# Input rows loaded, normed and projected in seven pieces, with the projections copied out by ScalarE

## What was changed

- The input comes in seven loads of seven tiles, each with its semaphore; the edges are loaded after them, the sources first.
- Statistics, square root and the rest of the norm are done per piece. Those of the first two pieces stand ahead of the table, the others inside its loop: two pieces ahead, VectorE takes the statistics after its fourth copy of a piece.
- The projection is copied from PSUM to the store's buffer by ScalarE, not VectorE. VectorE keeps the copy of the turned tile.
- The positions and masks of the edges, their turning and their copies stand behind the table's loop. Only the sources' part is inside it (conversion in the sixth piece, turning and the copy to `gidx` in the seventh). The masks' store to HBM stands behind the table's stores.
- The loops over tiles are unrolled. The gathers wait for `gidx_ready` in place of `steps_copied`.

```diff
+            def load_x(g):
+                end = min((g + 1) * U, NT - 1)
+                sp.dma_start(X[:, g * U:end, :], x[g * U * P:end * P, :].rearrange("(n p) f -> p n f", p=P)).then_inc(x_in[g], 16)
+
+            load_x(0)
             sp.dma_start(wA[:, :, 0:D], w_att.rearrange("(c p) f -> p c f", p=P)).then_inc(w_in, 16)
             sp.dma_start(a_bc, a_att.rearrange("h o -> (h o)").partition_broadcast(P)).then_inc(a_in, 16)
+            for g in range(1, NB):
+                load_x(g)
...
-            pool.wait_ge(steps_copied, 1)
+            pool.wait_ge(gidx_ready, 1)
             pool.wait_ge(att_sent[0], SENT * (PAIRS + 1))
...
+            def normalise(n):
+                g = n // U
+                if n % U == 0:
+                    act.wait_ge(norm_ready, g + 1)
+                if n % U == 1 and g + 1 < NB:
+                    deviation(g + 1)
+                act.wait_ge(h_tr, n + 1)
+                act.activation(tileS[:, n % 2, :], X[:, n, :], ACT.Relu, bias=shift[:, n:n + 1], scale=rstd[:, n:n + 1]).then_inc(h_ready, 1)
+
+            def save(n):
+                u = n % PAIR
+                if u % U == 0 and n >= PAIR:
+                    act.wait_ge(att_sent[u // U], n // PAIR * SENT)
+                act.wait_ge(proj_ready, n + 3)
+                act.activation(y_slot(u), dps[:, n % 2, 0:PX], ACT.Copy).then_inc(proj_copied, 1)
+
+            for n in range(NT + 2):
+                if n < NT:
+                    normalise(n)
+                if n >= 2:
+                    save(n - 2)
...
+            def input_statistics(g):
+                dve.wait_ge(x_in[g], 32 if g == NB - 1 else 16)
+                for n in range(g * U, (g + 1) * U):
+                    nc.vector.bn_stats(input_stats[:, n, :], X[:, n, :])
+                layernorm(input_stats, g * U, (g + 1) * U)
+
+
+            input_statistics(0)
+            scores_columns()
+            layernorm_end(1, 0, U)
+            input_statistics(1)
+            for n in range(NT):
+                g = n // U
+                dve.wait_ge(h_tr, n + 3)
+                dve.wait_ge(proj_ready, n + 1)
+                nc.vector.tensor_copy(tileT[:, n % 2, :, :], tps[:, n % 2, 0:D].rearrange("p (c m) -> p c m", c=2)).then_inc(hT_ready, 1)
+                if n % U == 2 and g + 1 < NB:
+                    layernorm_end(g + 2, (g + 1) * U, (g + 2) * U)
+                if n % U == 3 and g + 2 < NB:
+                    input_statistics(g + 2)
+                if n == (NB - 2) * U + 3:
+                    dve.wait_ge(src_in, 48)
+                    nc.vector.tensor_copy(srowf, schk).then_inc(src_f, 1)
+                if n == (NB - 1) * U + 3:
+                    dve.wait_ge(srcT, 1)
+                    for b in range(2):
+                        w = min(STEPS - b * 512, 512)
+                        last = nc.vector.tensor_copy(gidx[:, b * 512:b * 512 + w], agg[:, 2 + b, 0:w])
+                    last.then_inc(gidx_ready, 1)
 
             dve.wait_ge(edge_in, 16 * 11)
             link(nc.vector.tensor_copy(drowf, cur))
...
+            turn(0)
+            for n in range(NT):
+                if n + 1 < NT:
+                    turn(n + 1)
+                if n == (NB - 1) * U:
+                    pe.wait_ge(src_f, 1)
+                    for c in range(SC):
+                        last = nc.tensor.transpose(agg[:, 2 + c // 4, c % 4 * P:(c % 4 + 1) * P], srowf[:, c, :], ident[:])
+                    last.then_inc(srcT, 1)
+                pe.wait_ge(hT_ready, n + 3)
+                pe.wait_ge(proj_copied, n + 1)
+                for c in range(2):
+                    last = nc.tensor.matmul(dps[:, n % 2, 0:PX], tileT[:, n % 2, c, :], wA[:, c, :], start=(c == 0), stop=(c == 1))
+                last.then_inc(proj_ready, 1)
+
             pe.wait_ge(steps_f, 1)
+            pe.wait_ge(proj_copied, NT + 2)
```

More of the change, by code:

```diff
@@ L169, in program @@
     assert at[0] <= 3 * NODES
+    input_stats = masks.rearrange("p b v e -> p (b v e)")[:, 0:NT * 6].rearrange("p (n k) -> p n k", k=6)
     stats = ybuf[:].rearrange("p u f -> p (u f)")[:, 0:NT * 6].rearrange("p (n k) -> p n k", k=6)
@@ L181, in program @@
     cleared, consts, selectors = S("cleared"), S("consts"), S("selectors")
-    edge_in, src_in, x_in, w_in, a_in = S("edge_in"), S("src_in"), [S("x_in0"), S("x_in1")], S("w_in"), S("a_in")
+    edge_in, src_in, x_in, w_in, a_in = S("edge_in"), S("src_in"), [S(f"x_in{g}") for g in range(NB)], S("w_in"), S("a_in")
+    x_again = [S("x_again0"), S("x_again1")]
+    src_f, srcT, gidx_ready = S("src_f"), S("srcT"), S("gidx_ready")
     dve_step, pool_step = S("dve_step"), S("pool_step")
@@ L262, in _ @@
         def _(sp):
-            HX = NB // 2 * U
-            sp.dma_start(X[:, 0:HX, :], x[0:HX * P, :].rearrange("(n p) f -> p n f", p=P)).then_inc(x_in[0], 16)
+            def load_x(g):
+                end = min((g + 1) * U, NT - 1)
+                sp.dma_start(X[:, g * U:end, :], x[g * U * P:end * P, :].rearrange("(n p) f -> p n f", p=P)).then_inc(x_in[g], 16)
+            load_x(0)
             sp.dma_start(wA[:, :, 0:D], w_att.rearrange("(c p) f -> p c f", p=P)).then_inc(w_in, 16)
             sp.dma_start(a_bc, a_att.rearrange("h o -> (h o)").partition_broadcast(P)).then_inc(a_in, 16)
+            for g in range(1, NB):
+                load_x(g)
             sp.wait_ge(cleared, 1)
-            for v, chk in ((dst, cur), (src, schk)):
+            sp.dma_start(X[0:LAST, NT - 1, :], x[(NT - 1) * P:N, :]).then_inc(x_in[NB - 1], 16)
+            for v, chk in ((src, schk), (dst, cur)):
                 got = edge_in if v is dst else src_in
@@ L273, in _ @@
                 sp.dma_start(chk[PART:PART + 1, SC - 1, 0:REST], v[(ET - 1) * P:E].rearrange("(p e) -> p e", p=1)).then_inc(got, 16)
-            sp.dma_start(X[:, HX:NT - 1, :], x[HX * P:(NT - 1) * P, :].rearrange("(n p) f -> p n f", p=P)).then_inc(x_in[1], 16)
-            sp.dma_start(X[0:LAST, NT - 1, :], x[(NT - 1) * P:N, :]).then_inc(x_in[1], 16)
             C = P * P
@@ L286, in _ @@
             sp.dma_start(following[PART:PART + 1, SC - 1, 0:REST - 1], dst[(ET - 1) * P + 1:E].rearrange("(p e) -> p e", p=1)).then_inc(edge_in, 16)
-            sp.wait_ge(masks_ready, 1)
-            sp.dma_start(mask_table.rearrange("(c p) x -> p c x", p=P), step_masks.rearrange("p c v e -> p c (v e)")).then_inc(masks_sent, 16)
-            sp.dma_start(any_table.rearrange("(c p) v -> p c v", p=P), step_any).then_inc(masks_sent, 16)
             def send_att(i, count):
@@ L298, in _ @@
             all_tiles(sp, send_att, False)
+            sp.wait_ge(masks_ready, 1)
+            sp.dma_start(mask_table.rearrange("(c p) x -> p c x", p=P), step_masks.rearrange("p c v e -> p c (v e)")).then_inc(masks_sent, 16)
+            sp.dma_start(any_table.rearrange("(c p) v -> p c v", p=P), step_any).then_inc(masks_sent, 16)
             def load_masks(c):
@@ L324, in _ @@
             sp.wait_ge(step_summed, BATCHES[2 * PAIRED + 1][1] + CREDIT)
-            sp.dma_start(X[:, 0:XT, :], x[0:XT * P, :].rearrange("(n p) f -> p n f", p=P)).then_inc(x_in[0], 16)
+            sp.dma_start(X[:, 0:XT, :], x[0:XT * P, :].rearrange("(n p) f -> p n f", p=P)).then_inc(x_again[0], 16)
             sp.wait_ge(step_summed, BATCHES[2 * PAIRED + 2][1] + CREDIT)
-            sp.dma_start(X[:, XT:NT - 1, :], x[XT * P:(NT - 1) * P, :].rearrange("(n p) f -> p n f", p=P)).then_inc(x_in[1], 16)
-            sp.dma_start(X[0:LAST, NT - 1, :], x[(NT - 1) * P:N, :]).then_inc(x_in[1], 16)
+            sp.dma_start(X[:, XT:NT - 1, :], x[XT * P:(NT - 1) * P, :].rearrange("(n p) f -> p n f", p=P)).then_inc(x_again[1], 16)
+            sp.dma_start(X[0:LAST, NT - 1, :], x[(NT - 1) * P:N, :]).then_inc(x_again[1], 16)
             def send_y(k):
@@ L382, in _ @@
                                             bass.IndirectOffsetOnAxis(ap=gidx[:, t + s:t + s + 1], axis=0)).then_inc(att_landed[landing(c)], 16)
-            pool.wait_ge(x_in[0], 32)
+            pool.wait_ge(x_again[0], 16)
             for n in range(NT):
                 if n == HALF * PX // D:
-                    pool.wait_ge(x_in[1], 64)
+                    pool.wait_ge(x_again[1], 32)
                 pool.wait_ge(sums_taken, n + 1)
@@ L407, in _, with deviation @@
         def _(act):
[L410 to L425, removed]
+            def deviation(g):
+                act.wait_ge(var_ready, g + 1)
+                act.activation(rstd[:, g * U:(g + 1) * U], rstd[:, g * U:(g + 1) * U], ACT.Sqrt).then_inc(std_ready, 1)
+            deviation(0)
+            def normalise(n):
[17 more added lines that the diff above has]
+                    save(n - 2)
             def place_weights(c, at, size):
@@ L459, in _ @@
             act.activation(sqdeg[:], dinv[:], ACT.Sqrt).then_inc(std_ready, 1)
-            act.wait_ge(var_ready, 2)
+            act.wait_ge(var_ready, NB + 1)
             act.activation(rstd[:], rstd[:], ACT.Sqrt).then_inc(std_ready, 1)
```

(67 more changed lines are left out.)

## The computation

```python
h = jnp.maximum(_layernorm(x, axis=-1), 0.0)
x = x + _L0_gnn_ref(h, W, a, edges)   # h @ W for 4 heads of 64; softmax over a node's edges; weighted sum of h @ W
h = jnp.maximum(_layernorm(x, axis=-1), 0.0)
x = x + _L1_gnn_ref(h, edges, W0, W1) # five times: x = x @ W0[k].T + agg(x) @ W1[k].T
```

## Baseline

| what | us |
|---|---|
| median of three runs (lowest, highest) | 6711.24 (6708.61, 6714.8) |
| the profiled execution, its time | 6707.03 |
| its span in the profile | 6705.2 |
| GpSimd busy in the span | 4815.4 |
| VectorE's first pass over the edges (positions, masks) | starts at 35.66, ends at 47.1 |
| statistics of all input tiles | start at 50.99, take 16.39 |
| copies of the turned positions and indices out of PSUM | start at 70.32, end at 76.82 |
| first copy of a turned tile (L624) | starts at 78.03 |
| store of the masks to HBM, from issue to landing | 5.4 |

### One profiled run, no edit

One profiled execution on the slowest core, in us unless ns is written; L12 is line 12 of the kernel. 1 busy time (PEld: TensorE's weight loads), 2 busy tenths in 40 slices (PEclk: granted clock), 3 DMA queues, 4 the chain that ended last, 5 costly groups with the idle time before them and its releaser, 6 DMA issues.

```text
span 6705.2 us, 104475 instructions
## 1 busy us (share of the span) xinstructions
PE 5142.1 (77%) x24157; PEld 4091.2 (61%) x24157; DVE 5108.7 (76%) x11928; ACT 833.3 (12%) x3020; POOL 4815.4 (72%) x5076
## 2 busy tenths in 40 slices
PE   3577777578888877777777788887888887777777
PEld 3576767466666666666665666665666665555555
DVE  5687787878888877777777777777777777777777
ACT  1466565410000000000000000000000000000000
POOL 1777777347777767777777777777777776777776
PEclk9789898799999999999999999999999999999999
DMA  3444444143333333333333333334333333333333
GB/s 119 114 120 116 111 117 112 54 137 111 112 111 111 112 102 110 111 110 110 110 108 107 110 110 110 111 110 141 111 110 111 110 110 103 110 110 110 110 110 102
DMA packets 326639, 742.18 MB, mean 111 GB/s; under 512 B 87305, under 2 KB 166590, under 8 KB 326462
## 3 DMA queue, kind: packets, MB, share of 16 engines
q0 software_dynamic: 239616, 658.04, 34.7%
q1 hardware_dynamic: 86846, 82.19, 3.7%
HBM read 686.94 MB, written 52.95 MB: 110 GB/s over the span
## 4 chain that ended last, share of the span: by engine, by line
POOL 34%; PE 22%; issue 20%; DVE 12%; DMA 5%; DVEq 4%; ACT 1%; another core or an unknown queue 0%; POOLq 0%; ACTq 0%; SPq 0%
POOL RING L398 31%; PE psum L1065 14%; PE psum L993 5%; DMA RING<-y_table,gidx 4%; POOL RING L381 3%; DVE onehot L705 2%; DVE BOTH L837 2%; DVE RING L837 2%; DVE BOTH L740 1%; PE psum L1076 1%; DVEq L228 1%; DVEq L837 1%; PE psum L926 1%; ACT RING L438 1%; PE psum L1048 1%
## 5 line engine op out<-in xcount | busy, mean ns | idle before, releaser
L398 POOL DMA_INDIRECT RING<-y_table,gidx x4160 | 3962.5, 953 | 1382.0 <-issue 1205.0
L1065 PE MATMUL psum<-RING,onehot 128*128 128x256 f32 x16640 | 3968.1, 388 | 1118.0 <-DVE onehot L705 540.0
L1065 PEld LDWEIGHTS psum<-RING,onehot 128*128 128x128 f32 x16640 | 3049.7, 191 | 2028.4 <-DVE onehot L705 1558.7
L837 DVE TENSOR_TENSOR BOTH<-BOTH,psum 128x512 f32 x2496 | 1707.8, 684 | 540.5 <-PE psum L1065 535.1
L705 DVE TENSOR_SCALAR onehot<-iota_free,loc 128x256 f32<-128x256 f32 x4162 | 1537.2, 369 | 301.4 <-PE psum L1065 206.7
L837 DVE TENSOR_TENSOR RING<-RING,psum 128x512 f32 x1664 | 1137.6, 684 | 372.2 <-PE psum L1065 368.2
L381 POOL DMA_INDIRECT RING<-att_table,gidx x832 | 801.3, 963 | 387.2 <-issue 237.9
L993 PE MATMUL psum<-onehot,RING 128*87 128x128 f32 x4992 | 725.8, 305 | 195.9 <-DVE onehot L708 113.3
L993 PEld LDWEIGHTS psum<-onehot,RING 128*87 128x87 f32 x4992 | 650.3, 177 | 255.3 <-DVE onehot L708 134.6
L438 ACT ACTIVATE RING<-RING 128x64 f32<-128x64 f32 x2496 | 598.4, 335 | 0.3
L740 DVE TENSOR_TENSOR BOTH<-BOTH,psum 87x384 f32 x832 | 456.8, 549 | 126.6 <-PE psum L993 121.8
(11 more groups left out here) (171 smaller groups left out, 1288.3 us busy)
## 6 DMA issues: line engine op xcount, KB each, us to landing
RING<-y_table,gidx POOLq DMA_INDIRECT x4160, 2.7
y_table<-ybuf SPq DMA_DIRECT2D x245, 128.0 KB, 1.9
RING<-att_table,gidx POOLq DMA_INDIRECT x832, 2.8
res_table<-RING SPq DMA_DIRECT2D x1, 6272.0 KB, 25.1
BOTH<-res_table SPq DMA_DIRECT2D x1, 6272.0 KB, 28.4
out<-BOTH SPq DMA_DIRECT2D x48, 128.0 KB
BOTH<-mask_table SPq DMA_DIRECT2D x25, 192.0 KB
RING<-in_x SPq DMA_DIRECT2D x1, 4224.0 KB, 14.7
```

Source lines behind the costliest of these rows:

```text
L398: pool.indirect_dma_start(rows[:, t % BODY, :], None, table, bass.IndirectOffsetOnAxis(ap=gidx[:, t:t + 1], axis=0)).then_inc(rows_landed[ ...
L837: return nc.vector.tensor_tensor(t, t, agg[:, b, :].rearrange("p (w f) -> p w f", w=2), ALU.add)
L1065: last = nc.tensor.matmul(agg[:, s, w * D:(w + 1) * D], onehot[:, s, w * P:(w + 1) * P], rows[:, h * GROUP + s, 0:D], start=True, stop=True)
```

## Measured

Run time went down by 0.58%.

| kernel | median us | runs | ratio to before (95% interval) |
|---|---|---|---|
| before | 6710.18 | 6 | |
| changed | 6670.94 (6669.15 to 6674.58) | 6 | 0.9942 (0.9929 to 0.9955) |

The changed kernel is 39.2 us faster. Its profiled execution took 6674.58 us with a span of 6672.8 us; it was the longest of its six runs, so the two traces lie 32.4 us apart in span, less than the medians (39.2).

What follows compares the result with a forecast made beforehand. GpSimd's gathers were taken to set the pace, so the first gather moves the end almost one to one: 20 + 56 + 12.5 + 7 = 96 us, first gather near 98, 42 us earlier, giving 6669 us, range 6653 to 6690.

Steps and rivals of the forecast that it cites:

- The gathers set the pace, so the first gather moves the end one to one: Attention layer: GpSimd issues gathers one after another, about 1.25 us each; first gather, 140.38 us before, moves the end almost one to one.
- First turned tile near 20 us: Start of the table's loop: first turned tile copied at about 20 us, against 78 us before.
- The loop is stalled by blocks of statistics: Table's loop: VectorE's statistics and small norm operations come as blocks of about 4 us, stalling 2.5 us in each of five pieces.
- The sum to the first gather: Path to the first gather: 20 + 56 + 12.5 + 7 = 96 us, first gather near 98, 42 us earlier.
- the rest of the norm and the sources: Table's path: 7 us for the remaining norm work and the edges' sources.
- ScalarE's copy fits and is not what gains: Table's loop: ScalarE does 0.60 us for the norm and some 0.45 us for the copy, which still fits.
- three engines handing every tile over in turn at 2.6 us a tile: Rival, table's loop: table ends no earlier than before, then about 6725 us; slower was given 0.03.
- What moved behind the table stays hidden: Behind the table: positions, turning, masks and store take 20 us, then the 16.06 us memset; hidden with a few us to spare.
- 42 us expected: First gather: expected near 98 us, 42 us earlier than before, moving the kernel's end almost one to one.

## Looking back

### Why the prediction was right

The main cause of the 39.2 us: the wait for the edges and the work on edge positions and masks were taken out of the path to the attention table, and so the first gather starts 42.8 us earlier (97.55 us in place of 140.38). With this move, but with the statistics of all tiles ahead of the table's loop and VectorE copying the projection out, the kernel took 6673.4 us, 36.5 us less than before; with the input in two loads besides, 33.1 us less. What these two kernels keep of the rest is the input ahead of the edges and the unrolled loops. With everything but this move it took 6703.3 us, 6.6 us less than before, and the interval does not exclude no change. So what the title names, the seven pieces and ScalarE's copy, is not what gains.

- **The gathers set the pace, so the first gather moves the end one to one: held.** The prediction read this from the small wait of GpSimd for the consumers of the gathered rows, 15.2 us in 832 gathers. It is 20.1 us now. With the gathers of the changed kernel held back by 33.1 us and nothing else touched, the time rose by 33.0 us. The Trainium skill, page "DMA: Bandwidth & Descriptors", section "SWDGE vs HWDGE vs iDMA", says that for DMAs issued from GpSimd a core of that engine computes the descriptors in software. That fits the trace, in which a gather keeps the issuing engine busy 967 ns on average and the next follows about 0.3 us later; what the engine does in this time no run here shows.
- **First turned tile near 20 us: held, 17.77 us.** Two things make it up, seen where only the position work was moved and the input still came in seven loads: there the first tile is copied at 36.18 us, 41.9 us before the 78.03 of the kernel before. 18 us of these are the positions, masks and copies that left the path (35.66 to 47.1 and 70.32 to 76.82 us in the kernel before). The other 24 us are score columns, statistics and norm, which now run in the time in which VectorE had stood idle for the edges, 31.4 us in the trace of before. Statistics inside the loop take off the other 18.4 us, and the loop gives most of them back.
- **The loop is stalled by blocks of statistics: held, and slightly under-sized.** I gave 2.5 us for each of five pieces. TensorE waited 2.3 us in each, 11.4 us in all, and its loop is 15.1 us longer than with all statistics ahead of it (72.6 against 57.6), 3.0 us a piece; 1.4 us of the difference is the stretch at a lower clock that is told at the end, and 2.3 us are not accounted for.
- **The sum to the first gather: right by luck in its parts.** It was 20 us to the first tile, 56 for the loop, 12.5 for the stalls, 7 for the rest of the norm and the sources, and 2 from there to the first gather, 98 in all. The runs showed 17.8, 57.6, 15.1, nothing to be seen (the loop without the blocks takes 57.6 us, as the loop of before did) and 7.1, which makes 97.55. The 7 us that the norm and the sources did not cost make up for the stalls, too small by 2.6, and for the last term, too small by 5: in the kernel before 4.8 us pass from the last copied tile to the first gather, and here the last store to the table took 2.3 us longer to land than there, which is told at the end.
- **ScalarE's copy fits and is not what gains: held.** It takes 0.39 us a tile (0.45 estimated). With all statistics ahead of the loop, giving the copy back to VectorE left the loop at 58.1 us against 57.6, and the time at 6673.4 against 6674.1 us. Inside a loop that also holds the statistics it was not tried. The outcome that was weighed against it, three engines handing every tile over in turn at 2.6 us a tile, did not come: the loop takes 1.5 us a tile, its stalls included.
- **What moved behind the table stays hidden: held.** From the last copy of a turned tile to the clearing of the sums that follows the position work (a memset of 16 us) it took 25.3 us where I had estimated 20. VectorE's passes took 16.3 us of them; then it stood idle for 8.7 us, in which the stores of the masks landed. Only 2 us of this come from the gathers beside the store: it took 7.6 us from issue to landing, 5.3 us with the gathers held back, and the memset then started 2.1 us sooner. VectorE still waited 9.15 us for the first batch.
- **42 us expected, 39.2 measured.** The first gather moved 42.8 us, and the interval of the gain, 30 to 48 us, holds both numbers. But the kernels of the experiments also gained 2 to 5 us less against before than their first gathers moved, also the one whose gathers were held back until positions, masks and their store were done. So contention of the masks' store with the gathers does not explain it. In the traces, one for each kernel, the stretch from the first gather to the end of the span is longer than before in all six, by 4.6 to 10.4 us. It is not one stage that grew: the 832 gathers take 1053.5 to 1056.9 us from first start to last (1053.6 before), and the rest lies behind them, in the end of the attention layer and in the five layers that follow. What all six share beside the earlier work on the table, such as the unrolled loops, was not tried by itself. What the 3.6 us are stays open.

What the seven pieces as such bring is small: the early first load was worth 6.3 us of the first gather where the other parts of the change were absent, and statistics inside the loop 2.7 us, because this loop, which TensorE fills, has no room for a block of 3.7 us with two tiles of buffer.

### What to carry to other kernels

Where one queue of work runs unbroken to the end, look for what its first item truly needs, and put all other preparation behind it, in the time in which the consumers wait for the first batch: here 18 us of position work left the path by a change of order, and 24 us of other work moved into the time in which VectorE had waited for the edges. Interleaving work into a loop that another engine fills paid little here: 18.4 us saved ahead of the loop came back as a loop 15.1 us longer. A kernel with only the start of that queue held back costs one line and shows whether the path argument holds.

### What was not expected of the hardware

One of the five stalls cost more than the stall. Windows of the changed kernel (start:end and length, then busy time of PE, PEld, DVE, ACT, POOL with counts, then granted TensorE clock, DMA share, GB/s):

```profile
18.00:20.00 2.00, 1.35 (x4) 1.16 (x5) 0.61 (x2) 1.08 (x3) 0.00 (x0) 1.00 1.11 350
...
36.00:38.00 2.00, 0.10 (x1) 0.00 (x0) 1.75 (x10) 0.71 (x2) 0.00 (x0) 1.00 0.65 224
...
39.00:40.00 1.00, 1.00 (x6) 0.88 (x5) 0.10 (x1) 0.43 (x2) 0.00 (x0) 0.75 0.73 250
40.00:41.00 1.00, 1.00 (x4) 0.68 (x3) 0.33 (x1) 0.45 (x1) 0.00 (x0) 0.50 0.47 155
```

and its timeline of TensorE around them:

```profile
19.13 1.97 PE L931 MATMUL psum<-wA,tileT 128*128 128x264 f32 x4
...
38.37 1.16 PE L931 MATMUL psum<-wA,tileT 128*128 128x264 f32 x4 [2.28 <-DVE tileT L590]
39.37 0.50 PE L916 MATMUL psum<-ident,onehot 128*128 128x128 f32 x2
39.66 1.96 PE L931 MATMUL psum<-wA,tileT 128*128 128x264 f32 x4
41.42 0.63 PE L916 MATMUL psum<-ident,onehot 128*128 128x128 f32 x2
41.85 1.58 PE L931 MATMUL psum<-wA,tileT 128*128 128x264 f32 x4
```

After TensorE had been idle for 2.28 us and back at work for about a microsecond, its granted clock fell from 1.00 to 0.50, that is from 2.4 to 1.2 GHz, until after 42 us; the four matmuls of a tile took 1.96 us and then 1.58 us, in place of 1.06 for a tile at 1.00, which makes the 1.4 us. After the other four stalls, of the same length, it stayed at 1.00. The Trainium skill, page "TensorE: Matmul & The Clock Gate", section "What's actually happening", says that the throttled state is the default and that activity releases it. The fall after an idle stretch fits that, with the 0.50 of the row beside it; why the other four stalls brought none, no run here shows. At the start of the loop, from 19.13 us, the four matmuls of the first tile took 1.97 us too, though the records show 1.00 there as from the beginning of the span: up to the loop's first tiles the recorded clock of this trace does not fit the durations.

The last store to the table, on which the first gather waits, also took longer than the others. DMA rows of the changed kernel, 92.5 to 96.7 us (queue, packets, MB, share; then the store, its size and us to landing), and, below the dots, of the kernel in which the positions alone were moved, 96.3 to 97.7 us:

```profile
q8 instruction: 1, 0.02, 2.6%
att_table<-ybuf SPq DMA_DIRECT2D x1, 132.0 KB, 4.0
...
att_table<-ybuf SPq DMA_DIRECT2D x1, 132.0 KB, 1.7
```

In the changed kernel a load of instructions, one packet of 16 KB, started at 93.71 us, while the store was under way, and took 1.73 us; the store's last rows moved behind it, and it landed 4.0 us after its issue. The same is seen in the kernel with the gathers held back (3.9 us) and in the one with all statistics ahead of the loop (3.4). In the other four traces no such load starts between the store's first and last row, and it landed after 1.7 us. So about 2.3 us of the way to the first gather go with this load; that it is the cause was not tried by itself.
